# Attribute rows of the edge stage: issued by ScalarE one group of four steps ahead, in place of SyncE

**Profile.** The page is one execution under the profiler, slowest core; times in us unless marked ns, Lnnn a source line. Parts: engine busy times, 40 slices in busy tenths (PEclk is TensorE's granted clock), DMA queues, the critical chain, the costliest instruction groups (busy, mean ns, idle before and its releaser), DMA issues.

```text
span 5631.9 us, 138988 instructions
## 1 busy us (share of the span) xinstructions
PE 4934.1 (88%) x42810; PEld 4205.7 (75%) x42810; DVE 3170.9 (56%) x9378; ACT 1755.3 (31%) x3785; POOL 2091.4 (37%) x2575
## 2 busy tenths in 40 slices
PE   1899999998888888888888888659998999999998
PEld 1799999998777777777777777459996666666665
DVE  7899999996555555555555555630003444444444
ACT  2555555555111111111111111210001444445445
POOL 6211111111777777777777777000000111111000
PEclk8999999999999999999999999879998999999999
DMA  6344444444555555555555555037774554554554
GB/s 169 148 205 198 192 191 205 205 199 166 134 132 133 131 133 129 134 131 132 133 134 132 132 132 134 9 137 294 291 290 187 190 183 175 190 182 176 189 182 160
DMA packets 464597, 943.57 MB, mean 168 GB/s; under 512 B 107346, under 2 KB 395970, under 8 KB 426898
## 3 DMA queue, kind: packets, MB, share of 16 engines
q1 hardware_dynamic: 307586, 751.13, 36.3%
q0 software_dynamic: 58304, 121.69, 8.9%
q10 hardware_dynamic: 98640, 69.90, 5.0%
HBM read 691.90 MB, written 250.56 MB: 167 GB/s over the span
## 4 chain that ended last, share of the span: by engine, by line
PE 65%; POOL 11%; issue 10%; DMA 5%; DVE 4%; ACT 3%; DVEq 2%; ACTq 0%; POOLq 0%; SPq 0%
PE ps L1132 20%; POOL BIG L695 11%; PE ps L965 10%; PE ps L987 9%; PE ps L950 7%; PE ps L1065 4%; PE ps L1063 4%; DMA BIG<-table,IDX 4%; PE ps L1075 4%; PE ps L948 2%; DVEq L378 1%; PE ps L1064 1%; ACT ACC L805 1%; PE ps L1019 1%; PE ps L1110 1%
## 5 line engine op out<-in xcount | busy, mean ns | idle before, releaser
L695 POOL DMA_INDIRECT BIG<-table,IDX x1664 | 1617.4, 972 | 536.4 <-issue 463.1
L1481 DVE TENSOR_TENSOR ACC<-ACC,ps 128x257 f32 x1664 | 703.0, 422 | 575.0 <-PE ps L1075 547.6
L1063 PE MATMUL ps<-T,BIG 128*128 x3328 | 710.5, 297 | 320.4 <-DMA BIG<-table,IDX 205.4
L1063 PEld LDWEIGHTS ps<-T,BIG 128*128 128x128 f32 x3328 | 557.3, 205 | 424.3 <-issue 414.1
L1075 PE MATMUL ps<-BIG 128*128 128x257 f32 x3328 | 811.9, 387 | 0.0
L1065 PE MATMUL ps<-BIG,ident 128*128 128x128 f32 x3328 | 785.9, 320 | 0.0
L965 PE MATMUL ps<-H,ACC 128*128 128x128 f32 x4802 | 690.5, 284 | 0.0
L1075 PEld LDWEIGHTS ps<-BIG 128*128 128x128 f32 x3328 | 616.9, 196 | 74.9 <-DVE ACC L1481 0.3
L833 ACT ACTIVATE IDX<-SRC 128x4 int32 (+1 forms) x416 | 85.2, 205 | 1828.7 <-PE ps L1065 1796.8
L950 PE MATMUL ps<-T,BIG 128*128 128x98 bf16 x9408 | 633.1, 206 | 0.0
L948 PE MATMUL ps<-BIG 128*128 128x98 bf16 x3136 | 569.5, 207 | 70.0 <-ACT ACC L805 53.2
(11 more groups left out here) (233 smaller groups left out, 6330.2 us busy)
## 6 DMA issues: line engine op xcount, KB each, us to landing
weight_mat<-ACC SPq DMA_DIRECT2D x49, 3136.0 KB, 9.3
BIG<-weight_mat SPq DMA_DIRECT2D x49, 3136.0 KB, 10.2
BIG<-count_mat SPq DMA_DIRECT2D x73, 1568.0 KB, 6.5
REL_WT<-count_mat SPq DMA_DIRECT2D x72, 1568.0 KB, 6.6
BIG<-in_edge_attr SPq DMA_DIRECT2D x1664, 64.0 KB
count_mat<-BIG SPq DMA_DIRECT2D x49, 1568.0 KB, 12.8
BIG<-rel_tab ACTq DMA_DIRECT2D x416, 128.0 KB
BIG<-table,IDX POOLq DMA_INDIRECT x1664
```

The lines of the kernel that those rows point to most:

```text
L695: pool.indirect_dma_start(G[:, q * QUAD + u, :], None, tables[1], bass.IndirectOffsetOnAxis(ap=IDX[:, q, u:u + 1], axis=0)).then_inc(gathe ...
L1063: pe.matmul(to, DT[:, q % 2, u * P:(u + 1) * P], T1[:, b[q * QUAD + u], :], start=True, stop=False)
L1481: dve.tensor_tensor(to, to, PS[4 + u][:, 0:2 * F + 1], ALU.add).then_inc(slots_free, 1)
```

**Timings so far.**

| | us |
|---|---|
| time, median of 3 executions (lowest, highest) | 5630.8 (5628.5, 5633.8) |
| time of the profiled execution | 5633.7 |
| its span in the profile | 5631.9 |
| a stretch of the edge stage, 1500 to 3300 us: 88 bodies | 1800 |
| in it, GpSimd busy, and idle before its gathers | 1370.2 and 429.9 |
| in it, TensorE matmuls idle before L1063, VectorE idle before L1481 and L1486 | 258.5, and 480.5 and 354.2 |

**Reference program.**

```python
# layer 1, per edge
msg_in = jnp.concatenate([x[src], x[dst], edge_attr], axis=-1)
msgs = jnp.maximum(msg_in @ mW1 + mb1, 0.0) @ mW2 + mb2
agg = jax.ops.segment_sum(msgs, dst, num_segments=num_nodes)
# layer 3, for each of three inner layers
msg = h[src] + h_edge_attr          # h_edge_attr: (206250, 128)
agg = jax.ops.segment_sum(msg, dst, num_segments=n)
```

**Patch.** SyncE's loop over the bodies goes. ScalarE issues the same 1,664 loads: those of group q + 1 behind the ReLU of group q, ahead of its two other DMAs; those of the first group before the loop. It reads four start rows per group, where SyncE read sixteen per body.

```diff
@@ SyncE
-            sp.wait_ge(regs_in, 96)
-            sp.wait_ge(acc_ready, 3)
-            with sp.Fori(0, BODIES) as i:
-                first = registers(ENG.SP, start_row, i, EDGES - P)
-                for q in range(QUADS):
-
-                    sp.wait_ge(slots_free, i * U + (q + 1) * QUAD)
-                    for u in range(q * QUAD, (q + 1) * QUAD):
-                        sp.dma_start(HE[:, u, F:2 * F], attr128[bass.ds(first[u], P), :]).then_inc(attr_in[q], 16)
@@ ScalarE
+            def attr_rows(i, q):
+
+                first = registers(ENG.Activation, start_row, i, EDGES - P, -q * QUAD, QUAD)
+                act.wait_ge(slots_free, i * U + (q + 1) * QUAD)
+                for u in range(QUAD):
+                    act.dma_start(HE[:, q * QUAD + u, F:2 * F], attr128[bass.ds(first[u], P), :]).then_inc(attr_in[q], 16)
+
             def act_quad(i, q, more):
 
                 act.wait_ge(pre_ps, i * QUADS + (q + 1))
@@
                 act.activation(HE[:, q * QUAD:(q + 1) * QUAD, 0:F], PS[q % 2][:, :].rearrange("p (u f) -> p u f", f=F), ACT.Relu).then_inc(relu_done, 1)
+                if q + 1 < QUADS:
+                    attr_rows(i, q + 1)
+                elif more:
+                    attr_rows(i + 1, 0)
                 if more:
                     load_quad(i * U + (q + QUADS) * QUAD, q)
@@
             act.wait_ge(at_out, 16 * PARTS)
+            act.wait_ge(regs_in, 96)
             for q in range(QUADS):
                 load_quad(q * QUAD, q)
+            attr_rows(0, 0)
```

**After the run.** The edit cost 3.7% of the run time.

The changed kernel takes 5840.6 us (median of 8, 5836.9 to 5844.6) against 5630.6 us (median of 8, 5628.2 to 5634.8) of the kernel before: a ratio of 1.0373, 95% interval 1.0361 to 1.0384, so 210 us more. The span of the profiled execution went from 5631.9 to 5838.2 us.

A forecast was written before the change was run, and what follows sets the result against it. GpSimd was taken to bound the edge stage at 5.11 us per group; ScalarE's 1.04 + 1.6 + 2.6 = 5.25 us, about 5.4 us with gaps, would replace it, adding 125 us: 5760 us, range 5650 to 5990 us.

The forecast's parts named there:

- GpSimd bounds the stage before, and SyncE's issues cost nothing: Edge stage: GpSimd's gathers and idle time fill 1800 us, about 5.11 us per group; removing SyncE's issues gives nothing back.
- The prediction's way to a faster kernel: Edge stage: GpSimd stays the bound, gathers take 0.955 us instead of 0.972 us, 5605 us; faster by over 0.2% had chance 0.06.
- ScalarE's queue becomes the bound: Edge stage: ScalarE's queue needs about 5.4 us per group, over GpSimd's 5.11 us.
- gaps and late rows: ScalarE's queue: gaps for waits and late landing of attribute rows raise a group from 5.25 to about 5.4 us.
- The work that was there already: ScalarE's queue, from its index copy to the end of its second DMA issue: 1.04 us per group.
- Four issues: ScalarE's queue: four attribute issues of 0.333 us with some 0.07 us of register work, 1.6 us per group.
- The register load: ScalarE's queue, every group: pointer read, then four values at about 1.3 us; 2.6 us with the arithmetic between.
- +125 us: Edge stage: 0.3 us more for each of 416 groups, since ScalarE's queue exceeds GpSimd's 5.11 us.
- Rows that land late, holding TensorE: Edge stage: attribute rows issued behind one ReLU are wanted about one group later, which can hold TensorE at body ends.
- The pointer read kept within a body: ScalarE's register loads: if the pointer stays in a register within a body, ScalarE needs about 4.2 us per group.

**Why the prediction was right in direction and short in size.**

**The main cause.** In the edge stage GpSimd needed 5.11 us per group of four steps, and the change filled ScalarE's instruction queue with 5.62 us per group: 0.51 us x 416 groups = 212 us of the measured 210 us. What filled it were two things that SyncE's queue had carried before at no cost: register loads, now 2.1 us in every group where SyncE made one per four groups, and attribute issues, 1.98 us per group. GpSimd then waited for ScalarE's index copies: 163.3 us in 1800 us, against 37.5 us before. With two register loads per body in place of four, and all else of the change kept, the kernel took 5630.6 us, the time of before; with half of the attribute issues given back to SyncE but two register loads per group on ScalarE it took 6207.1 us (one execution).

**GpSimd bounds the stage before, and SyncE's issues cost nothing: right.** Removing them gave nothing back: with two register loads per body, SyncE issuing none of the attribute loads, the kernel took 5630.6 us, and with half of the attribute issues given back to SyncE and one register load per group 5630.1 us, both the time of before within 0.1%. The Trainium skill ("Trainium Kernel Development and Optimization", Key Constraints) says that DMAs issued from SyncE, ScalarE and GpSimd interleave on the same 16 DMA engines, and that issuing from several engines at once saves only issue time. The runs agree: with all attribute loads in ScalarE's queue and that queue not full, the time is 5630.6 us. The prediction's way to a faster kernel had the gathers fall from 0.972 to 0.955 us each with SyncE's queue gone. With two register loads per body they took 0.969 us, and the time stayed.

**ScalarE's queue becomes the bound: right.** The profile after shows a group back to back in 5.41 us, against the forecast 5.4 us. That closeness is luck: the forecast's terms gave 5.25 us, with 0.15 us added for gaps and late rows, and the terms were off in both directions. The work that was there already was forecast at 1.04 us and took 1.34 us: the gap of 0.20 us to the next group was left out, the issue of the narrow attributes grew by 0.22 us (0.31 to 0.53 us, as in every group with a register load, see the last point below), and 0.12 us between the ReLU and the first issue now counts with the register load. Four issues were forecast at 1.6 us and took 1.98 us: the durations of the records and some register work were added, but the queue starts one issue per 0.50 us. SyncE's timeline before showed it already, with four issues in 1.89 us from the first start to the last end. The register load was forecast at 2.6 us and took 2.09 us: the values took 0.67 us for four, not the estimated 1.3 us.

**+125 us: the mis-sized term.** The forecast was 0.3 us per group over the bound; it was 0.51 us. Most of the rest is the end of each body. The last group of a body took 6.16 us on average (5.8 to 6.8 us), the other three 5.54, 5.44 and 5.39 us, so that the mean rose to about 5.62 us. In one last group of a body (6.25 us), the step from the last issue to the next index copy is 0.34 us longer, the stretch of the register load 0.39 us and that of the attribute issues 0.10 us longer than in the group before it. The loop's branch stands in the first of these steps; that it is the reason is argued, not shown, and why the load lasts longer there is open.

**Rows that land late, holding TensorE: wrong.** In 1800 us TensorE waited 1.1 us for attribute rows, though each group's rows were issued only one group ahead.

**The pointer read kept within a body: did not happen.** There were 319 pointer reads for 319 reads of values. Had it held, a group would have taken by this estimate 5.41 us less about 1.1 us, 4.3 us, below GpSimd's 5.11 us; with half of the issues given back to SyncE, ScalarE's queue took 4.38 us for a group, and nothing was lost.

**What to carry to other kernels.**

An engine's queue has a budget of its own that its busy time does not show: add up the time from one start to the next, not the durations, of everything the queue issues or loads, and compare that sum, over a whole loop body, with the period of the engine that sets the pace. A register load through a pointer costs 1.07 us for the pointer before the first value comes, so load many values at once and rarely: with all attribute issues on ScalarE, four loads of four values per body cost this kernel 210 us, and two loads cost it nothing. Moving DMA issues to another engine was free here up to that engine's budget, and beyond it every microsecond counted in full.

**What the runs showed of the hardware.**

- A read of registers from DRAM took 0.67 us (median) for four values on ScalarE, about 1.55 us for twelve on ScalarE (1.50 to 1.72 us in eighteen bodies, with two register loads per body) and 1.92 us for SyncE's sixteen. The median read of the pointer ahead of it took 1.07 us in each of these kernels. From four values to twelve that is some 0.11 us for each value more; for sixteen it is 0.12 us per value. The Trainium skill ("Runtime: NRT & Kernel Launch", Instruction fetch mechanics) states about 200 ns per register even in bulk; here the measurement decides, and it is less.
- An attribute issue whose record lasts 0.34 us occupies ScalarE's queue for 0.50 us: two register operations of 37 and 29 ns and gaps stand between two issues.
- The same small issue (the narrow attributes) took 0.31 us before and 0.53 us after. With two register loads per body both stand in one kernel: 0.53 us or more in each of the 175 groups with a register load that can be read in full, and 0.31 us in 175 of the 176 without one. So it goes with the register load of its group, of four values or of twelve, and not with the number of attribute issues; by what means is open.
